# Larger first loads, units of four adjacent heads, a pre-broadcast mask, and group 0 standardised by two engines in an eight-core gated cross-attention block

## The diff under test

The first loads are cut differently. Before, group 0's rows came in two loads by partitions (0 to 63, 64 to 127), and wq and wk in four loads of 256 KB on two queues. Now the rows come in two loads by elements (0 and 1, then 2 and 3, 128 partitions each), and wq and wk lie side by side in one tensor that is loaded in two loads of 512 KB, the first at once on ScalarE's queue. The mask is stored 128 times in memory and read per partition; before, one copy was broadcast by the load. SyncE no longer waits for the first weights before it issues the later loads. The host orders the weights so that a unit is four adjacent heads. Elements 2 and 3 of group 0 are standardised by GpSimd, which has also computed the power. The first unit of A is folded before the transposes, and `t_first(p)` waits for a unit at p = 0, 2, 4, 6, where it waited for two units at p = 0 and 4. Warming matmuls go from 18 to 15 and from 3 to 2. The order of the programs of all four computing engines is changed throughout.

```diff
         def of_unit(tile, n):
-            m = n // 2
-            return tile[:, :, :].rearrange("p (c e) d -> p e c d", e=2)[:, n % 2, 4 * m:4 * m + 4, :]
+            return tile[:, 4 * n:4 * (n + 1), :]
 # SyncE
-            sp.dma_start(raw[0:DH, 0:GB, :], kv_in[0, 0:DH, :, :]).then_inc(raw_in[0], 16)
-            for n in range(2):
-                pairs = slice(NC // 2 * n, NC // 2 * (n + 1))
-                sp.dma_start(w_qk[:, 1, pairs, :], wkT[n]).then_inc(wqk_in[n], 16)
-            sp.wait_ge(wqk_in[0], 32)
-            sp.dma_start(mask_u8[:, :, :].rearrange("p b f -> p (b f)"),
-                         mask.partition_broadcast(P)).then_inc(mask_in, 16)
-            sp.dma_start(row[:, :, :], rows).then_inc(rows_in, 16)
+            sp.dma_start(raw[:, 0:2, :], kv_in[0][:, 0:2, :]).then_inc(raw_in[0], 16)
+            sp.dma_start(raw[:, 2:GB, :], kv_in[0][:, 2:GB, :]).then_inc(raw_late_in, 16)
+            sp.dma_start(col[:, :], cols).then_inc(cols_in, 16)
+            sp.dma_start(w_qk[:, :, NC // 2:NC, :], wqkT[1]).then_inc(wqk_in[1], 16)
 # TensorE
             def kv_transposes(g):
                 pe.wait_ge(z_done, g + 1)
                 if g == 0:
+                    pe.wait_ge(z_late_done, 1)
                     pe.wait_ge(ident_done, 1)
 ...
-                if p % 4 == 0:
-                    pe.wait_ge(a_lo_done, p // 2 + 2)
+                if p % 2 == 0:
+                    pe.wait_ge(a_lo_done, p // 2 + 1)
 ...
-            keep_warm(18)
+            keep_warm(WARMING)      # 15
+            a_fold(0)
             kv_transposes(0)
-            a_fold(0)
+            keep_warm(2)
             a_fold(1)
-            keep_warm(3)
             t_first(0)
 ...
             b_fold(0)
+            scores(0, 1)
             kv_transposes(1)
-            scores(0, 1)
 # ScalarE
-            act.dma_start(raw[DH:P, 0:GB, :], kv_in[0, DH:P, :, :]).then_inc(raw_in[0], 16)
-            act.dma_start(col[:, :], cols).then_inc(cols_in, 16)
-            for n in range(2):
-                pairs = slice(NC // 2 * n, NC // 2 * (n + 1))
-                act.dma_start(w_qk[:, 0, pairs, :], wqT[n]).then_inc(wqk_in[n], 16)
+            act.dma_start(w_qk[:, :, 0:NC // 2, :], wqkT[0]).then_inc(wqk_in[0], 16)
+            act.dma_start(mask_u8[:, :, :].rearrange("p b f -> p (b f)"),
+                          mask).then_inc(mask_in, 16)
+            act.dma_start(row[:, :, :], rows).then_inc(rows_in, 16)
             load_exp_table()
+            a_hi_part(0)
             latents(0)
-            a_hi_part(0)
+            context(0)
             a_hi_part(1)
             a_hi_part(2)
-            gates()
             a_hi_part(3)
-            context(0)
 # VectorE
+                    if g == 0 and b == 2:
+                        dve.wait_ge(raw_late_in, 16)
                     mm = dve.bn_stats(kv_st[:, g % 2, b, :], raw[:, GB * g + b, :])
 ...
-                for b in range(GB):
+                for b in range(2 if g == 0 else GB):
                     mm = dve.tensor_scalar(raw[:, GB * g + b, :], raw[:, GB * g + b, :], kv_mv[:, e, b, 0:1],
 ...
             standardise(0)
+            a_lo_part(0)
             lat_lo(0)
-            a_lo_part(0)
 # GpSimd
+            def standardise_late():
+                pool.wait_ge(ln_rstd, 1)
+                for b in (2, 3):
+                    mm = pool.tensor_scalar(raw[:, b, :], raw[:, b, :], kv_mv[:, 0, b, 0:1], kv_r[:, 0, b:b + 1],
+                                            ALU.subtract, ALU.mult)
+                mm.then_inc(z_late_done, 1)
 ...
             rstd(0)
+            standardise_late()
             mask_rows()
-            b2_gate()
             rstd(1)
```

More of the change, by code:

```diff
@@ L30 @@
 MASKED = 3.0e38
-WARMING = 18
-KEPT_WARM = 3
+WARMING = 15
+KEPT_WARM = 2
 THIRDS = 3
@@ L616, in _ @@
             p_transposes(4, 0)
-            p_transposes(4, 1)
+            u_half(3, 0)
             scores(6, 0)
             t_beside(2, 4)
+            p_transposes(4, 1)
             u_half(3, 1)
+            y_quarter(0, 0)
+            t_beside(2, 5)
+            u_half(4, 0)
             scores(6, 1)
-            t_beside(2, 5)
-            y_quarter(0, 0)
+            u_half(4, 1)
             t_beside(2, 6)
             p_transposes(5, 0)
-            u_half(4, 0)
+            p_transposes(5, 1)
@@ L627, in _ @@
             scores(7, 0)
+            scores(7, 1)
             t_beside(2, 7)
-            p_transposes(5, 1)
-            u_half(4, 1)
-            scores(7, 1)
+            y_quarter(0, 1)
+            p_transposes(6, 0)
             kv_transposes(3)
-            y_quarter(0, 1)
+            u_half(5, 0)
             scores(8, 0)
-            p_transposes(6, 0)
+            scores(8, 1)
+            u_half(5, 1)
+            p_transposes(6, 1)
+            y_quarter(0, 2)
             t_beside(3, 0)
-            u_half(5, 0)
@@ L638, in _ @@
[L638 to L643, removed]
             u_half(6, 0)
             scores(9, 0)
-            y_quarter(0, 2)
+            t_beside(3, 1)
+            p_transposes(7, 0)
+            p_transposes(7, 1)
             u_half(6, 1)
+            t_beside(3, 2)
+            scores(9, 1)
             t_beside(3, 3)
-            scores(9, 1)
-            p_transposes(7, 1)
+            scores(10, 0)
@@ L651, in _ @@
+            t_beside(3, 4)
+            y_quarter(0, 3)
             p_transposes(8, 0)
+            t_beside(3, 5)
             u_half(7, 0)
-            t_beside(3, 4)
-            scores(10, 0)
-            u_half(7, 1)
[L656 to L660, removed]
+            scores(10, 1)
+            p_transposes(8, 1)
+            scores(11, 0)
+            p_transposes(9, 0)
+            y_transposes(0)
@@ L674, in _ @@
+            p_transposes(10, 1)
+            u_half(10, 0)
             scores(12, 1)
-            p_transposes(10, 1)
-            x_transposes(0)
[L677 to L682, removed]
+            y_quarter(1, 2)
+            scores(13, 0)
+            p_transposes(11, 0)
+            u_half(10, 1)
+            p_transposes(11, 1)
+            x_transposes(0)
@@ L895, in _ @@
             pt_hi_half(2, 1)
+            exp_half(3, 1)
+            t_beside(2, 0)
+            exp_half(4, 0)
             u_hi_half(1, 1)
-            t_beside(2, 0)
-            exp_half(3, 1)
             u_hi_half(2, 0)
             t_beside(2, 1)
-            exp_half(4, 0)
+            exp_half(4, 1)
             pt_hi_half(3, 0)
-            exp_half(4, 1)
             t_beside(2, 2)
+            exp_half(5, 0)
             pt_hi_half(3, 1)
-            exp_half(5, 0)
+            t_beside(2, 3)
@@ L907, in _ @@
             u_hi_half(2, 1)
-            t_beside(2, 3)
-            exp_half(5, 1)
             u_hi_half(3, 0)
+            context(2)
             t_beside(2, 4)
-            context(2)
             pt_hi_half(4, 0)
             u_hi_half(3, 1)
+            pt_hi_half(4, 1)
+            exp_half(5, 1)
             t_beside(2, 5)
-            pt_hi_half(4, 1)
+            u_hi_half(4, 0)
             exp_half(6, 0)
+            exp_half(6, 1)
+            pt_hi_half(5, 0)
             t_beside(2, 6)
-            u_hi_half(4, 0)
@@ L920, in _ @@
-            exp_half(6, 1)
+            gates()
+            pt_hi_half(5, 1)
+            u_hi_half(4, 1)
             t_beside(2, 7)
-            pt_hi_half(5, 0)
-            pt_hi_half(5, 1)
             exp_half(7, 0)
+            exp_half(7, 1)
+            pt_hi_half(6, 0)
             latents(3)
             context(3)
-            exp_half(7, 1)
+            u_hi_half(5, 0)
+            u_hi_half(5, 1)
+            exp_half(8, 0)
             t_beside(3, 0)
-            u_hi_half(4, 1)
@@ L930, in _ @@
-            pt_hi_half(6, 0)
-            u_hi_half(5, 0)
+            pt_hi_half(6, 1)
+            exp_half(8, 1)
             t_beside(3, 1)
-            exp_half(8, 0)
-            u_hi_half(5, 1)
-            pt_hi_half(6, 1)
+            exp_half(9, 0)
+            t_beside(3, 2)
             pt_hi_half(7, 0)
-            exp_half(8, 1)
-            t_beside(3, 2)
+            pt_hi_half(7, 1)
+            t_beside(3, 3)
+            exp_half(9, 1)
+            t_beside(3, 4)
             u_hi_half(6, 0)
@@ L955, in _ @@
+            t_beside(3, 6)
             u_hi_half(8, 0)
-            t_beside(3, 6)
             exp_half(11, 0)
             t_beside(3, 7)
+            u_hi_half(8, 1)
+            u_hi_half(9, 0)
             pt_hi_half(9, 1)
-            u_hi_half(8, 1)
+            pt_hi_half(10, 0)
             exp_half(11, 1)
+            pt_hi_half(10, 1)
+            u_hi_half(9, 1)
             exp_half(12, 0)
[L963 to L966, removed]
+            u_hi_half(10, 0)
@@ L1209, in _ @@
             max_half(0, 0)
+            t_first(7)
             standardise(1)
-            t_first(7)
             rsum_half(0, 0)
@@ L1216, in _ @@
             max_half(0, 1)
+            mask_half(1, 0)
             lat_lo(1)
```

(161 more changed lines are left out.)

213 lines of the change are left out of this document (95 added, 118 removed).

## The computation

```python
lat = layernorm(layernorm(x)) * gl + bl           # 64 latents
kvi = concat([layernorm(ctx) * gm + bm, lat])      # 128 rows
q, k, v = lat @ Wq, kvi @ Wk, kvi @ Wv             # 16 heads x 64
p = softmax(where(mask, (q * 64**-0.5) @ k.T, -inf))
x = x + tanh(g_xattn) * ((p @ v) @ Wo)
h = gelu((layernorm(x) @ U1) @ V1 + b1)            # rank 32, 512 wide
out = x + tanh(g_ffn) * ((h @ U2) @ V2 + b2)
```

## Where the time went without the edit

| | before |
|---|---|
| time, median of 3 runs | 147.37 us (146.66 to 147.52) |
| time of the profiled execution | 146.89 us |
| its span on the slowest core | 145.1 us (all cores 144.0 to 145.1) |
| TensorE busy | 138.2 us, 95% |
| ScalarE busy | 114.5 us, 79% |
| VectorE busy | 106.4 us, 73% |
| GpSimd busy | 68.3 us, 47% |
| TensorE in the chain that ended last | 93% of the span |

### Its profile

The page is one execution under the profiler, slowest core; times in us unless marked ns, Lnnn a source line. Parts: engine busy times, 40 slices in busy tenths (PEclk is TensorE's granted clock), DMA queues, the critical chain, the costliest instruction groups (busy, mean ns, idle before and its releaser), DMA issues.

```text
span 145.1 us, 3137 instructions; the slowest of 8 cores (144.0 to 145.1 us)
## 1 busy us (share of the span) xinstructions
PE 138.2 (95%) x1069; PEld 123.3 (85%) x1069; DVE 106.4 (73%) x279; ACT 114.5 (79%) x400; POOL 68.3 (47%) x76
## 2 busy tenths in 40 slices
PE   6998999999999999999999999999999999999960
PEld 2377989989989999999999999999999999996630
DVE  1547799999898859678887587697979564656651
ACT  1256498999999999999999968968984893697820
POOL 1204144995802998849307995526333370143000
PEclk9999999999999999999999999999999999999997
DMA  3949900004000000000000000000000000000112
GB/s 84 249 138 315 273 10 5 5 0 145 0 0 0 5 0 2 0 5 0 0 5 0 2 2 2 5 0 0 0 5 0 0 0 5 2 0 0 36 37 76
DMA packets 3296, 5.11 MB, mean 35 GB/s; under 512 B 624, under 2 KB 1776, under 8 KB 3280
## 3 DMA queue, kind: packets, MB, share of 16 engines
q1 hardware_dynamic: 2768, 4.24, 10.0%
q10 hardware_dynamic: 512, 0.66, 1.5%
HBM read 4.38 MB, written 0.52 MB: 34 GB/s over the span
## 4 chain that ended last, share of the span: by engine, by line
PE 93%; DVE 2%; issue 1%; POOL 1%; ACT 0%; POOLq 0%; DVEq 0%
PE bank L376 20%; PE bank L317 15%; PE bank L319 14%; PE bank L318 14%; PE bank L421 10%; PE bank L459 5%; PE bank L557 5%; PE bank L324 2%; PE bank L529 2%; PE bank L339 1%; PE bank L515 1%; PE bank L502 1%; PE bank L410 1%; DVE a_lo L1060 1%; PE bank L477 1%
## 5 line engine op out<-in xcount | busy, mean ns | idle before, releaser
L789 ACT ACTIVATE probs<-bank,neg_max 128x128 f32<-128x128 f32 x128 | 46.2, 403 | 3.3 <-DVE neg_max L1085 3.3
L1428 POOL TENSOR_TENSOR probs<-probs,rsum 128x512 f32<-128x512 f32 x32 | 33.0, 1042 | 31.2 <-DVE rsum L1092 31.1
L376 PE MATMUL bank<-kvT,tT 128*128 128x128 f32 x256 | 33.7, 275 | 0.0
L376 PEld LDWEIGHTS bank<-kvT,tT 128*128 128x128 f32 x256 | 31.9, 191 | 2.1 <-ACT probs L789 0.7
L789 ACT ACTIVATION_READ_ACCUMULATOR probs<-bank,neg_max 128x1 f32 x128 | 31.0, 243 | 0.0
L1102 DVE TENSOR_TENSOR pt_lo<-bank,pt_hi 128x512 fp32r<-128x512 f32 x30 | 19.9, 683 | 4.0 <-ACT pt_hi L796 4.0
L1085 DVE TENSOR_REDUCE neg_max<-bank 128x4 f32<-128x512 f32 x32 | 21.9, 684 | 0.6
L770 ACT ACTIVATE tT<-bank 128x512 f32<-128x512 f32 x29 | 18.4, 634 | 3.9 <-PE bank L319 3.6
L796 ACT ACTIVATE pt_hi<-bank 128x512 fp32r<-128x512 f32 x30 | 17.7, 623 | 4.3 <-PE bank L421 3.0
L1080 DVE TENSOR_TENSOR bank<-bank,mask_add 128x256 f32<-128x256 f32 x32 | 13.7, 427 | 9.2 <-PE bank L376 8.9
L317 PE MATMUL bank<-latT_hi,a_hi 128*128 128x256 f32 x64 | 19.7, 308 | 0.4 <-DVE a_lo L1060 0.4
(11 more groups left out here) (104 smaller groups left out, 268.4 us busy)
## 6 DMA issues: line engine op xcount, KB each, us to landing
w_qk<-wkT SPq DMA_DIRECT2D x2, 256.0 KB, 4.4
w_qk<-wqT ACTq DMA_DIRECT2D x2, 256.0 KB, 5.6
w_vo<-wvT SPq DMA_DIRECT2D x1, 512.0 KB, 5.5
w_vo<-wo SPq DMA_DIRECT2D x1, 512.0 KB, 6.5
raw<-kv_in SPq DMA_DIRECT2D x1, 512.0 KB, 8.3
x<-x_in SPq DMA_DIRECT2D x1, 512.0 KB, 3.8
out<-raw SPq DMA_DIRECT2D x3, 128.0 KB, 1.8
raw<-kv_in SPq DMA_DIRECT2D x1, 256.0 KB, 3.9
```

Source lines behind the costliest of these rows:

```text
L376: mm = pe.matmul(sc_bank[h][:, n * P:(n + 1) * P], tT[:, g % 2, k, 2 * c:2 * c + 2, :].rearrange("p h q -> p (h q)"), kvT[:, g % 2, k, :], ...
L789: mm = act.activation(probs[:, e, c, :], sc_bank[h][:, n * P:(n + 1) * P], ACT.Exp, bias=neg_max[:, e, c:c + 1], accum_out=sums[:, e, c:c ...
L1428: pool.tensor_tensor(v, v, rsum[:, s % 2, HB * h:HB * (h + 1)].unsqueeze(2).to_broadcast([P, HB, KV]), ALU.mult).then_inc(probs_done, 1)
```

## Measured

Change in run time: +1.7%.

The changed kernel takes 149.61 us (median of 5 runs, 148.49 to 150.55), the kernel before 147.37 us in the same session (5 runs, 146.40 to 147.75). The ratio is 1.0167, with a 95% interval of 1.0128 to 1.0207: slower, where 146.3 us and a range of 145.2 to 147.6 had been predicted.

What follows compares the result with a forecast made beforehand. TensorE was taken as never idle from 12 us to nearly the end, so only an earlier `t_first` could gain: 11.99 - 10.7 - 0.3, about 1.0 us. Forecast 146.3 us, 145.2 to 147.6 8 times in 10.

Steps and rivals of the forecast that it cites:

- A gain had to come from the start: Start, before the first `t_first` matmul: TensorE never idles from 12 us to nearly the end, so only an earlier `t_first` gains.
- the reordered middle: Middle of the kernel: order changes, work stays the same, TensorE has no idle time to win; nothing booked.
- From the transposes the latents take 2.25 us: Start: latents ready 2.25 us after transposes put at 8.3 us, so `t_first` could begin near 10.6 to 10.7.
- the whole predicted gain: Start: `t_first` near 10.6 to 10.7 us instead of 11.99, a gain of 1.3 us before 0.3 is taken back.
- GpSimd's two tiles take about 1.22 us: Before the transposes: 0.61 us per 128x128 operation, against 1.11 us for VectorE's four; transposes put at 8.3, not 8.14.
- I take 0.3 us back for a later second half: First loads: rows share the DMA engines with a 512 KB load from the first moment; 0.3 us off the gain.
- the sum: Whole forecast, all from the start: 11.99 - 10.7 - 0.3, about 1.0 us gained.
- The other side: Start and middle: second row load over a microsecond late, GpSimd late, start gain gone, small gaps; ends near 148.3 us.
- a microsecond of small gaps: Where ScalarE is full: in the slower case the new order opens a microsecond of small gaps.
- slower by over 1%: Whole kernel: chance 0.14, beside 0.38 for faster by over 1% and 0.48 for within 1%.

## Afterwards

### Why the prediction was wrong

The main cause is the new plan of the first loads. It puts half of group 0's rows (128 KB) second on SyncE's queue, while 512 KB of weights stand first on ScalarE's. Before, the rows stood at the heads of both queues, with 1 MB of weights issued behind them by 3 us, so it is their place and not the amount that changed for the worse; with the rows put back at both heads and all else as changed, their statistics began at 4.02 to 4.37 us again. That half arrived 1.3 to 2.7 us later than its statistics had begun before, TensorE ran dry waiting, and on five of eight cores its clock then fell to half. With every load of the start put back, and the new program order kept, the kernel took 1.004 times the time before instead of 1.017. With the row loads alone cut by elements in the kernel before, it took 1.012 times.

The slowest core, number 7, adds up. Its transposes began at 11.52 us where they had begun at 8.19, 3.33 us later: 2.63 us for the rows (the third element's statistics would have begun at 4.19 + 0.44 = 4.63 us and began at 7.26), 0.65 us because the stretch from the power to the transposes grew from 2.23 to 2.88 us with GpSimd in it, and 0.05 us between the statistics and the power. From the transposes to the first real product it took 3.88 us, before 3.84: the change would have made it 2.26 us, as on the three cores at the full clock, and the half clock took the 1.6 us back. Behind that point core 7 took 133.2 us, before 132.3: 0.9 us more, with the clock low until 17.9 us. In all 3.33 + 0.04 + 0.93 = 4.3 us, which is 148.6 - 144.3.

Point by point:

- *A gain had to come from the start; for the reordered middle nothing was booked, as its work is the same.* Right. From the first real product to the end it took 132.1 to 132.3 us on the three cores that kept the clock, and 132.0 to 133.1 us before. Behind that point the reorder of all four engines bought and cost nothing that shows.
- *From the transposes the latents take 2.25 us, and the first product starts as soon as they are ready.* Right at the full clock, and only there: 2.26 us on three cores, where it took 3.84 before. It was close, though: on core 2 the latents were ready 2.21 us after the transposes began, and the second fold, which TensorE's program has ahead of that product and which no term held, ended after 2.15. At half clock the second fold came last (15.47 us on core 7, the latents at 14.20). Where rows and weights came early, the whole predicted gain was there: with the late rows moved to the head of ScalarE's queue one core began at 10.54 us and had a span of 143.1 us, against 144.0 to 145.1 before.
- *GpSimd's two tiles take about 1.22 us.* Mis-sized. They took 1.64 us (825 ns each), where VectorE's four had taken 1.11. I had taken the price from another operation of that engine with the same shape, 0.61 us, that has one scalar operation where this has two. It cost 0.4 us more than booked on every core.
- *"I take 0.3 us back for a later second half" of the rows.* This is the step that failed. It was 1.3 us on the best core and 2.6 to 2.7 on the worst. The sharing with the 512 KB was seen, but taken for a small thing, when the bytes at the head of the other queue were four times those of this load. The queues' view of core 7 after the change, from 3 to 7.4 us (packets, MB, share of the 16 engines), and the same view from 0 to 7 us show it:

```profile
q10 hardware_dynamic: 483, 0.74, 63.8%
q1 hardware_dynamic: 298, 0.19, 14.9%
```

```profile
q10 hardware_dynamic: 454, 0.72, 39.0%
```

  ScalarE's queue (q10) moved 0.74 MB in the very stretch in which SyncE's (q1), with 128 KB of rows due, moved 0.19. Its 0.72 MB by 7 us, when the rows were not in yet, are more than the 0.52 MB (512 KB) of weights: at least 0.2 MB was the mask and the constants by row, which the change had moved there, and which before waited until the first weights were in. The rows were late without that too (with only the row loads cut by elements in the kernel before, the third element's statistics began at 4.83 to 7.11 us), but what it adds was not measured alone. The Trainium skill, on its page "DMA: Bandwidth & Descriptors", section "Queues, rings and completion order", says that each DMA engine goes round robin between the queues for which it has work, a whole packet at a time. The trace agrees in that the row load, issued at 1.17 us, did not land before parts of the mask and the constants had moved, issued on the other queue at 1.41 and 2.05 us; but the shares were far from equal, 0.74 against 0.19 MB. Moving that load to the head of ScalarE's queue brought the statistics of all four elements to 3.46 to 4.18 us on every core; holding back SyncE's later loads instead left the second half of them at 5.99 to 7.20, and the ratio at 1.021.

- *The granted clock was in no term of the sum.* It should have been: the change cut the warming matmuls, let the first fold go ahead, and so left TensorE with nothing to do until the transposes. With ten more plain matmuls in that hole no core lost the clock (none had a mean below 0.994 in eight runs), and the ratio fell from 1.017 to 1.008, though the rows were as late. The two parts are about equal in size; in the changed kernel the second followed from the first, since it was the late rows that left TensorE idle.
- *The other side: the second row load lands over a microsecond late, GpSimd starts late, and the new order opens a microsecond of small gaps; 148.3 us.* The late load is the case that came, by 1.3 to 2.7 us; the small gaps did not come (132.1 to 132.3 us from the first real product on, at the full clock), and the half clock, which was no part of it, took their place. I had given slower by over 1% a chance of 0.14. I weighed it on one core. The time is that of the slowest of eight, and the landing of a contended load differed by 1.4 us between them (5.85 to 7.26 us), so the bad case of one core is the usual case of eight.

The experiments also show why no single repair brought it back. With the rows loaded as before, but the weights still in one 512 KB load, the ratio was 1.018: the first fold now waited for weights, until 9.5 to 10.6 us on five cores. With the late rows at the head of ScalarE's queue three of ten runs took 146.5 to 146.8 us, but two of eight cores had late first weights in the profiled execution, and the median of all ten was 148.5 us, 1.0 us above that of before (over the five shortest the ratio was 0.997). With that and SyncE's later loads held too the ratio was 1.024: the second half of the weights was late. TensorE's program is in order, so it needs rows, first weights and second weights each by its own time, and before the change the order (transposes, then folds) asked for them in the order in which they landed.

What stays open is the last 0.4%: with all the old loads and the new order the first fold waited for weights on all cores, to 7.65 to 8.40 us, and in six of ten runs a core had a mean clock of 0.987 or 0.988. That folding ahead of the transposes is the whole of that isn't shown.

### What to carry to other kernels

Price a load by what stands ahead of it on all queues, not by its own size, and put the bytes that the longest chain needs at the head of every queue; that alone is not enough, as no load plan tried here beat the kernel before over all its runs. Where an engine's program is in order, the first operand that it asks for must be the first that lands; on eight cores take the worst core's landing. Before you remove warming matmuls, look at how long TensorE may then wait on the worst core: waits of 1.8 to 3.2 us came before the half clock on five of eight cores here, while waits of 1.5 to 2.4 us left the other three at the full clock, and that fall about doubled the loss.

### What the hardware did that I had not expected

- **Two queues did not share evenly.** On core 7, 0.74 MB against 0.19 MB in 4.4 us, with both queues loaded. On core 5, whose rows came 1.4 us sooner, it was 0.75 against 0.43 MB.
- **The clock fell on some cores and not on others after nearly the same idle time.** TensorE stood idle 2.28 us before the transposes on core 2, which kept the full clock, and 1.79 us on core 3, which was at half from 11 to 14 us. The Trainium skill's page "TensorE: Matmul & The Clock Gate", Part 1, says that the gate follows how busy the array has been, on a rhythm of its own that a kernel's start doesn't reset. The two cores fit that (2.28 us idle at 1.00, 1.79 us at 0.50), but no run here shows the rhythm itself.
- **The half clock outlasted the idle time.** Core 7 idled 2.75 us and then had the low clock from about 11 to 17.9 us, with TensorE busy for 6.5 of the 7 us from 11 to 18. The windows of core 7 and then of core 2 (length, busy us of TensorE, its weight loads, VectorE, ScalarE and GpSimd, then granted clock, DMA share, GB/s):

```profile
11.00:18.00 7.00, 6.48 (x34) 5.39 (x35) 2.40 (x4) 3.65 (x7) 1.47 (x2) 0.51 0.68 232
```

```profile
11.00:18.00 7.00, 6.89 (x63) 6.26 (x62) 4.76 (x14) 5.08 (x10) 0.69 (x1) 1.00 0.70 201
```

  In the same seven microseconds core 7 shows 34 matmuls in the trace and core 2 shows 63, and both rows call TensorE over nine tenths busy. A busy share says nothing of the work done until the clock is read beside it.
